# Attention probabilities turned by VectorE blocks and quarter copies instead of TensorE transposes

### Which function is being tuned?

```python
b, c, n = 2, 512, 4096            # x after group norm, 64 x 64 positions; tc = 256
q = proj(proj(xf, q_w1), q_w2)    # proj: 1x1 conv, gain and bias per channel, ReLU
k = proj(proj(kv_in, k_w1), k_w2)
v = proj(kv_in, v_w)
sim = einsum('bcn,bcm->bnm', q, k) * tc ** -0.5
attn = softmax(sim, axis=-1)
ctx = einsum('bnm,bcm->bcn', attn, v)
out = x + proj(ctx, o_w)
```

### What was edited?

The transposes leave TensorE. VectorE now transposes the 32x32 blocks of 1024 keys in one instruction, out of one buffer of the probabilities into the next, and SyncE issues sixteen copies from SBUF to SBUF that bring each quarter of 32 partitions to its place. ScalarE makes the high part and GpSimd the low part from SBUF. The probabilities of a whole tile (four chunks of 1024 keys) are kept, and take the place of the scores. TensorE computes all scores of tile t+1 before the context of tile t (six of eight at the end of a block); the freed PSUM banks give the scores four banks, and the output two SBUF buffers instead of four. The code of TensorE's new `context` reads whole chunks. The diff, cut to its core:

```diff
@@ -33,7 +33,7 @@
 TPB = BLK // P
 NT = HW // P
 NJ = HW // BLK
-HELD = 5
+HELD = 6
 CHUNK = 1024
...
@@ -53,7 +53,12 @@
 NWQ, NWKV = 6, 10
 NW = NWQ + NWKV

-RING_V, RING_S, RING_T, RING_PT, RING_CTX = 4, 2, 2, 3, 2
+RING_V, RING_S, RING_CTX = 4, 4, 2
+
+
+QUAD = 32
+NQ = P // QUAD
+KT = CHUNK // P

...
-        probs = sb("probs", [P, 2, CHUNK])
-        pt_hi = sb("pt_hi", [P, RING_PT, BLK], F32R)
-        pt_lo = sb("pt_lo", [P, RING_PT, BLK], F32R)
...
+        pt_raw = sb("pt_raw", [P, 2, NQ, KT, QUAD])
+        pt_lo = sb("pt_lo", [P, NCH, KT, P], F32R)
+        pt_hi = sb("pt_hi", [P, NCH, KT, P], F32R)
         ct_hi = sb("ct_hi", [P, NO, BLK], F32R)
...
+        y_out = sb("y_out", [P, 2, BLK])

...

         ps = ctx.enter_context(nc.psum_tensor("ps", [P, 8, BLK], F32))
-        S_BANK, T_BANK, CTX_BANK, CT_BANK, O_BANK, V_BANK = 0, 2, 4, 6, 7, 4
+        S_BANK, CTX_BANK, CT_BANK, O_BANK, V_BANK = 0, 4, 6, 7, 4

...
+            def pt_low(t):
+                for c in range(NCH):
+                    pool.wait_ge(pt_hi_done, t * NCH + c + 1)
+                    nc.gpsimd.tensor_tensor(pt_lo[:, c].rearrange("p m (a j) -> p m a j", a=NQ),
+                                            pt_raw[:, c % 2].rearrange("p a m j -> p m a j"),
+                                            pt_hi[:, c].bitcast(F32).rearrange("p m (a j) -> p m a j", a=NQ),
+                                            ALU.subtract)\
+                        .then_inc(pt_split, 1)
+
+            def attend(b, blk, last, more_images):
+                g = b * NBLK + blk
+                for i in range(TPB):
+                    if i == TPB - 1:
+                        if last and more_images:
+                            q_weights_low(b + 1)
+                        for co in range(NC):
+                            add_residual(g, co)
+                    if not last or i < TPB - 1:
+                        pt_low(g * TPB + i + 1)

...
@@ -354,38 +389,64 @@
                 sp.dma_start(x_res[:, 0], x[1:][bass.ds(b, 1), c, :, bass.ds(blk * BLK, BLK)]
                              .rearrange("b p n -> p (b n)")).then_inc(piece_in, 16)

+            def move_turned(t, c):
+
+                sp.wait_ge(pt_split, START + t * NCH + c - 1)
+                sp.sem_inc(raw_free, 1)
+                sp.wait_ge(turned, START + t * NCH + c + 1)
+                for d in range(NQ):
+                    for a in range(NQ):
+                        r = (a + d) % NQ
+                        sp.dma_start(pt_raw[r * QUAD:(r + 1) * QUAD, c % 2, a].rearrange("i m j -> i (m j)"),
+                                     probs[a * QUAD:(a + 1) * QUAD, c, r * KT * QUAD:(r + 1) * KT * QUAD])\
+                            .then_inc(pt_in[c], 16)
+
+            def turn_tile(t, between):
+                for c in range(NCH):
+                    move_turned(t, c)
+                    between(c)
+
             def attend(b, blk, last, more_images):
                 t0 = (b * NBLK + blk) * TPB
                 y0 = (b * NBLK + blk) * NC
-                sp.wait_ge(wo_split, b + 1)
+
+                def store_out(co):
+                    sp.wait_ge(y_ready, START + y0 + co + 1)
+                    sp.dma_start(out[bass.ds(b, 1), co, :, bass.ds(blk * BLK, BLK)]
+                                 .rearrange("b p n -> p (b n)"), y_out[:, co % 2])\
+                        .then_inc(y_stored[co], 16)
+                    if co + 2 < NC:
+                        load_res(b, blk, co + 2)
+
...
+                    own = i == TPB - 1
...
                         load_q(b, blk * TPB + i + 2, i % 2)
-                if more_images:
-                    if last:
+                    if not own:
+                        turn_tile(t0 + i + 1, lambda c: None)
+                    if last and more_images and i == TPB - 2:
...
+                if more_images:
                     sp.wait_ge(piece_read, START + t0 + TPB)
                 load_res(b, blk, 1)
                 load_res(b, blk, 0)
-                if last and more_images:
+                if not last:
+                    turn_tile(t0 + TPB, store_out)
+                    return
+                if more_images:
...
@@ -513,19 +577,18 @@
                 if c == 0:
                     act.wait_ge(max_ready, START + t + 1)
                     act.wait_ge(inv_ready, START + t - 1)
-                act.wait_ge(tposed, START + t * (2 * NCH) + 2 * c - 2)
-                nc.scalar.activation(probs[:, c % 2], scores[:, c * CHUNK:(c + 1) * CHUNK], ACT.Exp,
+                nc.scalar.activation(probs[:, c + 1], probs[:, c + 1], ACT.Exp,
                                      bias=neg_max[:, parity:parity + 1],
                                      accum_out=row_sums[:, parity, c:c + 1]).then_inc(probs_ready, 1)

-            def pt_high(t, j):
-                act.wait_ge(tposed, START + t * NJ + j + 1)
-
-                act.wait_ge(pv_done, START + t * NJ + j + 1 - (2 if j < 2 else RING_PT))
-                nc.scalar.copy(pt_hi[:, j % RING_PT], ps[:, T_BANK + j % RING_T]).then_inc(pt_hi_done, 1)
+            def pt_high(t, c):
+                act.wait_ge(pt_in[c], START + t * (16 * NQ * NQ) + 16 * NQ * NQ)
+                act.wait_ge(pv_done, START + t * NCH - NCH + c + 1)
+                nc.scalar.copy(pt_hi[:, c].rearrange("p m (a j) -> p m a j", a=NQ),
+                               pt_raw[:, c % 2].rearrange("p a m j -> p m a j")).then_inc(pt_hi_done, 1)

             def ctx_part_out(t, parity):
-                act.wait_ge(pv_done, START + t * NJ + NJ)
...
@@ -540,8 +603,8 @@

             def project_out(g, co):
                 act.wait_ge(o_ready, START + g * NC + co + 1)
-                act.wait_ge(y_stored[co], START + g * 16)
-                nc.scalar.activation(y_out[:, co], ps[:, O_BANK - co % 2], ACT.Relu,
+                act.wait_ge(y_stored[(co + 2) % NC], START + g * 16 + (16 if co >= 2 else 0))
+                nc.scalar.activation(y_out[:, co % 2], ps[:, O_BANK - co % 2], ACT.Relu,
                                      bias=aff[:, OB + co:OB + co + 1], scale=aff[:, OG + co:OG + co + 1])\
...
@@ -549,43 +612,44 @@
                 g = b * NBLK + blk
                 for i in range(TPB):
                     t = g * TPB + i
-                    more = not last or i < TPB - 1
-                    for j in range(NJ):
-                        pt_high(t, j)
-                        if j in (1, 3):
-                            exponential(t, i % 2, 2 + j // 2)
-                        if i > 0 and j == 2:
-                            ctx_part_out(t - 1, (i - 1) % 2)
-                        if i > 0 and j == 4:
-                            ct_high(t - 1, g * NC, i - 1)
-                        if j == 5 and (not last or i < TPB - 2):
+                    own = i == TPB - 1
+                    parity = (i + 1) % 2
+                    if not own:
+                        for c in range(NCH):
+                            exponential(t + 1, parity, c)
+                        if not last or i < TPB - 2:
                             q_high(i % 2, g * (TPB // 2) + i // 2 + 1, t * NJ + NJ)
-                    if i == TPB - 1:
-                        if last and more_images:
-                            q_weights_high(b + 1)
-                            deviation(b + 1)
+                        pt_high(t + 1, 0)
                         ctx_part_out(t, i % 2)
+                        pt_high(t + 1, 1)
+                        pt_high(t + 1, 2)
                         ct_high(t, g * NC, i)
-                        project_out(g, 0)
-                        if last and more_images:
+                        pt_high(t + 1, 3)
+                        continue
+                    if last and more_images:
+                        q_weights_high(b + 1)
+                        deviation(b + 1)
+                    if not last:
+                        q_high(i % 2, g * (TPB // 2) + i // 2 + 1, t * NJ + NJ)
+                    ctx_part_out(t, i % 2)
+                    ct_high(t, g * NC, i)
+                    for co in range(NC):
+                        project_out(g, co)
+                        if not last:
+                            exponential(t + 1, parity, co)
+                        if last and more_images and co == 0:
                             x_high_block(b + 1, 0, x_hi, HALVES)
-                        project_out(g, 1)
-                    if more:
-                        exponential(t + 1, (i + 1) % 2, 0)
-                        exponential(t + 1, (i + 1) % 2, 1)
-                project_out(g, 2)
-                project_out(g, 3)
+                    if not last:
+                        for c in range(NCH):
...
@@ -697,26 +763,15 @@
                               (q_lo[:, slot, c], k_hi[:, c, key_cols(j)])]
                 three(ps[:, S_BANK + j % RING_S], terms, scores_ready)

-            def turn(t, j):
-                if j % 2 == 0:
```

(223 more changed lines are left out.)

24 lines of the change are left out of this document (12 added, 12 removed).

### Where does the old version spend its time?

One profiled execution on the slowest core, in us unless ns is written; L12 is line 12 of the kernel. 1 busy time (PEld: TensorE's weight loads), 2 busy tenths in 40 slices (PEclk: granted clock), 3 DMA queues, 4 the chain that ended last, 5 costly groups with the idle time before them and its releaser, 6 DMA issues.

```text
span 2250.1 us, 34661 instructions
## 1 busy us (share of the span) xinstructions
PE 2136.8 (95%) x11704; PEld 1818.6 (81%) x11704; DVE 1199.9 (53%) x2500; ACT 917.6 (41%) x1538; POOL 277.6 (12%) x260
## 2 busy tenths in 40 slices
PE   0689999999999999999988999999999999999998
PEld 0578888888888888888876888888888888888886
DVE  5986654445454545454569665444444444444443
ACT  0653333444434343434367333343443343434343
POOL 0335400000000000000024450000000000000000
PEclk9999999999999999999999999999999999999999
DMA  6022100101101010101062220010101010101010
GB/s 212 21 73 75 57 17 17 49 23 42 35 30 43 23 51 21 47 18 52 10 222 77 94 70 8 12 35 12 35 12 35 12 38 9 47 0 47 0 43 29
DMA packets 75691, 98.50 MB, mean 44 GB/s; under 512 B 5120, under 2 KB 42240, under 8 KB 75648
## 3 DMA queue, kind: packets, MB, share of 16 engines
q1 hardware_dynamic: 75648, 97.94, 13.4%
HBM read 72.76 MB, written 25.17 MB: 44 GB/s over the span
## 4 chain that ended last, share of the span: by engine, by line
PE 89%; DVE 5%; issue 3%; POOL 1%; SPq 1%; ACT 1%; DMA 0%; POOLq 0%; DVEq 0%; ACTq 0%
PE ps L640 46%; PE ps L718 21%; PE ps L719 11%; PE ps L706 10%; DVE x_blk L849 1%; DVE bn_part L1164 1%; DVE max_part L1158 1%; PE ps L729 1%; POOL h_lo L242 1%; SPq L302 1%; DVE x_lo L856 0%; POOL w_lo L261 0%; DVE e_img L937 0%; DVE x_lo_odd L856 0%; ACT e_img L488 0%
## 5 line engine op out<-in xcount | busy, mean ns | idle before, releaser
L718 PE MATMUL ps<-v_hl,pt_hi 128*128 128x512 f32 x2048 | 770.4, 412 | 2.1 <-DVE pt_lo L966 2.1
L956 DVE TENSOR_SCALAR_CACHE_REDUCE scores<-ps 128x512 f32<-128x512 f32 x512 | 353.6, 691 | 606.2 <-PE ps L640 598.8
L525 ACT CAST pt_hi<-ps 128x512 fp32r<-128x512 f32 x512 | 298.8, 587 | 806.2 <-PE ps L706 805.9
L719 PE MATMUL ps<-v_hl,pt_lo 128*128 128x256 f32 x2048 | 574.6, 281 | 0.0
L966 DVE TENSOR_TENSOR pt_lo<-ps,pt_hi 128x512 fp32r<-128x512 f32 x512 | 352.6, 691 | 236.1 <-ACT pt_hi L525 236.1
L718 PEld LDWEIGHTS ps<-v_hl,pt_hi 128*128 128x128 f32 x2048 | 385.2, 188 | 75.7 <-issue 2.5
L640 PE MATMUL ps<-k_hi,q_hi 128*128 128x512 f32 x1024 | 417.7, 408 | 0.0
L640 PE MATMUL ps<-k_hi,q_lo 128*128 128x512 f32 x1024 | 401.7, 392 | 0.0
L640 PE MATMUL ps<-k_lo,q_hi 128*128 128x512 f32 x1024 | 400.2, 391 | 0.0
L719 PEld LDWEIGHTS ps<-v_hl,pt_lo 128*128 128x128 f32 x2048 | 388.0, 189 | 2.0
L517 ACT ACTIVATE probs<-scores,neg_max 128x1024 f32<-128x1024 f32 x256 | 293.7, 1149 | 108.5 <-DVE neg_max L961 108.5
(11 more groups left out here) (127 smaller groups left out, 2153.9 us busy)
## 6 DMA issues: line engine op xcount, KB each, us to landing
x_res<-in_x_dram SPq DMA_DIRECT2D x96, 256.0 KB, 3.1
x_img<-in_x_dram SPq DMA_DIRECT2D x16, 1024.0 KB, 10.6
out_dram<-y_out SPq DMA_DIRECT2D x64, 256.0 KB, 2.4
x_blk<-in_x_dram SPq DMA_DIRECT2D x28, 512.0 KB, 3.8
q_scratch<-lin SPq DMA_DIRECT2D x32, 256.0 KB, 2.1
q_raw<-q_scratch SPq DMA_DIRECT2D x64, 128.0 KB, 2.5
w_raw<-in_w_proj_dram SPq DMA_DIRECT2D x2, 1280.0 KB, 10.2
wg_raw<-in_w_glob_dram SPq DMA_DIRECT2D x2, 1024.0 KB, 14.0
```

The costliest lines, as they stand in the source:

```text
L525: nc.scalar.copy(pt_hi[:, j % RING_PT], ps[:, T_BANK + j % RING_T]).then_inc(pt_hi_done, 1)
L718: nc.tensor.matmul(bank, pt_hi[:, j % RING_PT, cols], v_hl[:, m], start=(m == 0), stop=False)
L719: last = nc.tensor.matmul(bank[:, 0:TC], pt_lo[:, j % RING_PT, cols], v_hl[:, m, 0:TC], start=False, stop=(m == NT - 1))
L956: nc.vector.tensor_scalar(scores[:, key_cols(j)], ps[:, S_BANK + j % RING_S], SCALE, None, ALU.mult, ALU.max, accum_out=blk_max[:, j:j + 1 ...
```

### How fast was the old version?

| what | value |
| --- | --- |
| median of three runs | 2252.45 us |
| span of the profiled execution | 2250.1 us |
| TensorE matmul busy | 2136.8 us (95%) |
| VectorE busy | 1199.9 us (53%) |
| ScalarE busy | 917.6 us (41%) |
| GpSimd busy | 277.6 us (12%) |
| DMA traffic | 98.50 MB, 13.4% of 16 engines' span |
| attention of the first image, 285 to 1092 us | TensorE busy 806.02 of 807.00 us, granted clock 1.00 (full speed) |
| one exponential of 128x1024 (ScalarE) | 1149 ns |
| one score copy of 128x512 from PSUM (VectorE) | 691 ns |

### Faster or slower?

The edit cost 73.5% of the run time.

The changed kernel takes 3906.79 us (median of four runs, 3902.83 to 3908.91), before 2252.11 us (four runs): a ratio of 1.735, 95% interval 1.732 to 1.737. It is 1655 us slower.

The account below looks back on a forecast made before the run. TensorE bounds the kernel before; afterwards the copy queue's loop takes some 30 us per tile, 38 and 40 at block ends. A block takes 138 us instead of 105, 16 blocks add 470 to 530 us: 2700 us, range 2170 to 2880.

Parts of the forecast that it names:

- a loop through this queue: Attention, copy queue: new scores may overwrite the probabilities only once copies have landed; some 30 us per tile.
- Its parts other than the issues: Same loop: about 3.4 us from last score to block transpose, about 2 landing, about 2 for last score copies.
- the price of an issue: Copies on one queue: 0.35 us each, taken from issues standing alone in the trace; 64 make 22.4 us per tile.
- size hardly mattered: Issues in the trace before: a transfer of half the size was hardly cheaper, so 0.35 us was taken per copy.
- the prediction's own terms: Whole attention: a block of four tiles takes about 138 us instead of 105; 16 blocks add some 470 to 530 us.
- The way to a gain: 32-row copies issue in 0.1 us, hide behind TensorE's 23 us; block ends stall; about 2130 us; chance of faster 0.25.
- The end of a query block: Last two tiles of a block: two output buffers put ScalarE behind two stores, copies behind GpSimd's additions; 38 and 40 us.
- The gain on TensorE: Attention: transposes off TensorE, 10% of the chain, about 225 us or 3.6 us per tile; floor about 2025 us.

### Why was the prediction right in its mechanism and wrong in its size?

**The main cause.** The kernel became 1655 us slower because 64 small copies per query tile are issued one after the other by a single queue, at 0.65 us each: 41.7 us of a tile of 48.75 us, where the whole tile took 26 us before. With half of the copies left out the kernel took 2583 us, 0.646 us less for each issue removed; with the same number of copies and a quarter of the bytes it took 3902 us; with one copy per chunk in place of sixteen and all bytes, 2159 us. So the number of issues made the difference, and not the bytes, the rows or the new order of the stages.

**That the time is set by a loop through this queue** was predicted, and is what the trace shows: new scores may overwrite the probabilities only once the copies have landed. The prediction summed 3.4 us to the first block transpose, the issues, 2 us to land and 2 us of score copies, about 30 us per tile. Its parts other than the issues, 7.4 us, answer to the 7.0 us that a tile of 48.75 us has beside its 41.7 us of issuing. At the end of the next tile the last copy had landed 1.4 us after the issuing ended (427.06 to 428.50 us), the last four score copies took 2.9 us (to 431.39), and maximum, exponential and block transpose 2.7 us (to 434.14, the first issue of the next series). So the mechanism was right and one term of the sum was mis-sized.

**The step that failed is the price of an issue.** The prediction took 0.35 us per copy, from issues that stand alone in the trace before: all of them loads from DRAM. It had noted that size hardly mattered, which is right, and carried the price over to a series of copies from SBUF to SBUF, which is wrong twice. When the same copies read from DRAM instead, the first of a series took 0.34 us and the following ones 0.42 us; from SBUF they took 0.59 us; and from the end of one issue to the start of the next another 0.06 us passes on average (0.04 us within a chunk, the rest between chunks). 0.35 + 0.07 + 0.17 + 0.06 = 0.65 us. On 64 x 64 copies the missing 0.30 us are 1229 us, and 2700 + 1229 = 3929 us, within 0.6% of the measured 3907 us. That closeness is partly luck: the prediction's own terms, 470 to 530 us on top of 2252 us, make 2722 to 2782 us and not 2700, and with 1229 us more they come out 1 to 3% too high. The same sum for copies that read from DRAM (0.48 us from start to start) gives 2700 + 4096 x 0.13 = 3232 us; measured 3202 us.

A warning stood in the trace before: two query loads in a row had taken 0.97 us together. Looked at one by one they are 0.46 and 0.47 us, 0.50 us from start to start, and not 0.38 as the lone one; the prediction read a distance of 0.43 us there and used 0.35. The range did not allow for it either: its upper end of 2880 us leaves 180 us above 2700, 0.04 us per issue, while 0.43 us per issue would have added 0.08 us to each, some 330 us. The way to a gain that the prediction weighed, an issue of 0.1 us, was off by a factor of almost six (0.59 us measured).

**The end of a query block** was predicted to cost two longer tiles, 78 us together, because two output buffers put ScalarE behind stores. With 0.30 us more for each of 128 copies that is 116 us. The first stores of two blocks lie 502.88 and 714.52 us from the start, 211.6 us apart; two ordinary tiles of that block take 95.9 us (550.32 to 646.17), so the other two take 115.8 us.

```profile
502.88 0.51 SPq L415 DMA_DIRECT2D out_dram<-y_out  x1
...
550.32 41.01 SPq L400 DMA_DIRECT2D pt_raw<-probs  x64
...
646.17 40.94 SPq L400 DMA_DIRECT2D pt_raw<-probs  x64
...
714.52 0.50 SPq L415 DMA_DIRECT2D out_dram<-y_out  x1
```

This step held, and by the wait that it named: at the end of the earlier block ScalarE waited 12.4 and 9.5 us for the first two stores. What made these waits so long is the same queue, in which each store stands behind sixteen copies: the first output was ready at 491.8 us, and its store was issued at 502.88 us, when the sixteen copies begun at 492.74 us were out.

**The gain on TensorE** was predicted at about 225 us, with 2130 us as the likely time if the copies hid behind TensorE. With one copy per chunk the time was 2159 us, 93 us below the kernel before: TensorE's matmuls were busy 175 us less, and 85 us of it were given back as idle time, of which the trace puts 77 us on scores that wait for VectorE's copies out of PSUM. So the idea of taking transposes off TensorE does bring time when the move costs few issues, though that run leaves the quarters unplaced and is no finished kernel.

Left open: why an issue from SBUF to SBUF takes longer than one from DRAM to SBUF, when a lone store from SBUF to DRAM took about as long as a lone load (0.36 us against 0.33 to 0.41 us, before the change). And whether a second issuing engine would have halved the queue's time was not tried. The Trainium skill ("Trainium Kernel Development and Optimization", Key Constraints) says that issuing from several engines saves only the sequencer's issue time; no run here shows it, but issue time is what bound this kernel.

### What carries over to other kernels?

Before a change turns one instruction into many small copies, count the issues per pass of the loop and multiply by the start-to-start distance of a series with the same kind of source, not by the length of a lone issue; here 0.65 us against 0.35 us, 64 times per tile. A queue can be the bottleneck with the DMA engines 80% idle, so the DMA share says nothing about it: look at the queue's own timeline for a merged row as long as the period. And follow which buffer the copies free; that wait is what turned a slow queue into an idle TensorE.

### What did the runs show of the hardware that was not expected?

- An issue on SyncE's queue had a price by source and by place in a series, and hardly by size: 0.34 us (first, from DRAM), 0.42 us (in a series, from DRAM), 0.53 us (first, from SBUF), 0.59 us (in a series, from SBUF), for copies into SBUF of 32 rows of 1 KB. A lone store of 256 KB from SBUF to DRAM took 0.36 us in the kernel before. With rows of 256 bytes it was 0.59 us too, and 0.60 us for 128 rows of 256 bytes; one copy of 128 rows of 4 KB alone took 0.465 us. The Trainium skill ("DMA: Bandwidth & Descriptors", Bandwidth) calls transfers under 64 KB descriptor-dominated, beside a table of loads that GpSimd issues. The runs here, with SyncE as the issuer, agree in that bytes did not matter, but the cost sat in issuing: these copies of 32 KB landed 1.9 us after their issue and the DMA engines were mostly idle.
- VectorE's block transpose of 128x1024 took 1245 ns, 1.2 ns per column, with a source and a destination that are read and written in runs of 32.
- TensorE's granted clock was lower where it had to wait: 0.77 on average over the first image's attention of the changed kernel, a mix of 2.4 and 1.2 GHz, with TensorE busy 934 of 1665 us. After one wait of 3.6 us the score matmuls followed each other at 0.43 us (341.6 to 347.3 us, granted clock 0.50) and then at 0.23 us (347.4 to 349.9 us, 0.99). The mean score matmul with k_hi and q_hi rose from 408 to 531 ns. With one copy per chunk the clock was 0.97. TensorE had slack in the changed kernel: from 400 to 1800 us VectorE's score copies waited 6.6 us for scores in all, and 797 us for DMA copies. So this is an effect of the waits and not their cause. The row of that stretch:

```profile
285.00:1950.00 1665.00, 933.98 (x3733) 738.84 (x3731) 405.49 (x876) 331.09 (x503) 333.86 (x155) 0.77 0.20 56
```
